# First cross-attention: two normalizations written by ScalarE as scaled identities, with the shift prepared on GpSimd

## The edit

`y` and `z` are no longer written by VectorE. ScalarE writes both as an identity with a scale for each row: `z` with scale `rs`, `y` with scale `rs` and bias `shift`, where shift is 0 - mean * rs. GpSimd makes `moved` (mean * rs) and `shift` by two operations on one column each, right behind the reciprocal square root. In ScalarE's order `norm_x` stands between the copy of the attended values and the copies of the projections, and `norm_y1` is the last stage of a step. GpSimd's `add_row` and TensorE's two transposes wait for ScalarE's semaphores instead of VectorE's; the statistics' buffer `mv` is also held until `moved` has been made.

```diff
--- before.py
+++ after.py
@@ -155,6 +155,7 @@
         y = sb("y", [P, 2, D])
         yT = sb("yT", [P, 2, DC, B])
         qT = sb("qT", [P, 2, DC, B])
+        shift, moved = sb("shift", [P, 2]), sb("moved", [P, 2])
         qb = sb("qb", [P, 2])
         sc = sb("sc", [P, 2, CTX])
         left = sb("left", [P, CTX])
@@ -186,15 +187,15 @@
         s_yT, s_q, s_sc, s_prT, s_av, s_out, s_zT, s_qkv = pe_sems = [
             sem(n) for n in ("yT_ps", "q_ps", "sc_ps", "prT_ps", "av_ps", "out_ps", "zT_ps", "qkv_ps")]
 
-        a_yT, a_q, a_sc, a_ex, a_prT, a_av, a_zT, a_qkv = act_sems = [
-            sem(n) for n in ("yT_sb", "q_sb", "sc_sb", "exp_sb", "prT_sb", "av_sb", "zT_sb", "qkv_sb")]
-
-        d_st, d_mv, d_y, d_top, d_max, d_left, d_pr, d_inv, d_x1, d_st1, d_mv1, d_y1, d_v2, d_z = dve_sems = [
-            sem(n) for n in ("st", "mv_r", "y_r", "top_r", "max_r", "left_r", "pr_r", "inv_r", "x1_r",
-                             "st1_r", "mv1_r", "y1_r", "v2_r", "z_r")]
-
-        g_ve, g_rs, g_row, g_ve1, g_rs1, g_ve2, g_rs2 = pool_sems = [
-            sem(n) for n in ("ve_r", "rs_r", "row_r", "ve1_r", "rs1_r", "ve2_r", "rs2_r")]
+        a_yT, a_q, a_sc, a_ex, a_prT, a_av, a_zT, a_qkv, a_y, a_z = act_sems = [
+            sem(n) for n in ("yT_sb", "q_sb", "sc_sb", "exp_sb", "prT_sb", "av_sb", "zT_sb", "qkv_sb", "y_r", "z_r")]
+
+        d_st, d_mv, d_top, d_max, d_left, d_pr, d_inv, d_x1, d_st1, d_mv1, d_y1, d_v2 = dve_sems = [
+            sem(n) for n in ("st", "mv_r", "top_r", "max_r", "left_r", "pr_r", "inv_r", "x1_r",
+                             "st1_r", "mv1_r", "y1_r", "v2_r")]
+
+        g_ve, g_rs, g_row, g_ve1, g_rs1, g_ve2, g_rs2, g_shift, g_moved = pool_sems = [
+            sem(n) for n in ("ve_r", "rs_r", "row_r", "ve1_r", "rs1_r", "ve2_r", "rs2_r", "shift_r", "moved_r")]
         g_const = sem("g_const_a")
         passed = sem("passed")
 
@@ -301,6 +302,17 @@
                                           bias=col("ln1b", c), scale=col("ln1w", c))
                 last.then_inc(a_zT, 1)
 
+            def norm_x(b):
+                act.wait_ge(g_shift, done(b.s))
+                act.activation(y[0:B, b.u, :], X[0:B, b.s, :], ACT.Identity, bias=shift[0:B, b.u:b.u + 1],
+                               scale=rs[0:B, b.u, 0:1]).then_inc(a_y, 1)
+
+            def norm_y1(b):
+                act.wait_ge(g_rs2, done(b.s))
+                act.wait_ge(d_y1, done(b.s))
+                act.activation(z[0:B, b.u, :], Y1[0:B, b.s, :], ACT.Identity,
+                               scale=rs[0:B, b.u, 2:3]).then_inc(a_z, 1)
+
             def projected(b):
                 act.wait_ge(s_qkv, done(b.s))
                 act.wait_ge(st_v[b.u], b.loaded)
@@ -310,7 +322,7 @@
                 act.copy(V[0:B, b.u, :], ps_qkv[0:B, 3 * B:3 * B + P]).then_inc(a_qkv, 1)
 
             pipeline(act, [(turned_y, 1), (turned_p, -1), (exponent, 0), (turned_z, -3), (query, 1), (attended, -1),
-                           (projected, -3), (scores, 1)])
+                           (norm_x, 2), (projected, -3), (scores, 1), (norm_y1, -2)])
 
         @block.gpsimd
         def _(pool):
@@ -333,11 +345,17 @@
 
             def norm_x(b):
                 rsqrt(0, b, mv[0:B, b.u, 0, 1:2], d_mv, g_ve, g_rs)
+                pool.wait_ge(g_rs, done(b.s))
+                pool.tensor_tensor(moved[0:B, b.u:b.u + 1], mv[0:B, b.u, 0, 0:1], rs[0:B, b.u, 0:1],
+                                   ALU.mult).then_inc(g_moved, 1)
+                pool.wait_ge(g_moved, done(b.s))
+                pool.tensor_tensor(shift[0:B, b.u:b.u + 1], zeros[0:B, 0:1], moved[0:B, b.u:b.u + 1],
+                                   ALU.subtract).then_inc(g_shift, 1)
 
             def add_row(b):
                 if not b.looped and b.s == 0:
                     pool.wait_ge(fold_out, 8)
-                pool.wait_ge(d_y, done(b.s))
+                pool.wait_ge(a_y, done(b.s))
                 pool.tensor_tensor(X[0:B, b.s, :], X[0:B, b.s, :], orow[0:B, :], ALU.add).then_inc(g_row, 1)
 
             def norm_x1(b):
@@ -361,14 +379,9 @@
 
             def aggregate_x(b):
                 dve.wait_ge(d_st, done(b.s))
+                dve.wait_ge(g_moved, reuse(b.s))
                 carry(dve, passed)
                 dve.bn_aggr(mv[0:B, b.u, 0, :], st[0:B, b.u, 0, :]).then_inc(d_mv, 1)
-
-            def norm_x(b):
-                dve.wait_ge(g_rs, done(b.s))
-                dve.tensor_scalar(y[0:B, b.u, :], X[0:B, b.s, :], mv[0:B, b.u, 0, 0:1], rs[0:B, b.u, 0:1],
-                                  ALU.subtract, ALU.mult).then_inc(d_y, 1)
-
 
             def source(b, r):
                 return sc[0:B, b.u, :] if r == 0 else left[0:B, :]
@@ -434,16 +447,9 @@
                 dve.tensor_scalar(v2[0:B, b.u:b.u + 1], mv[0:B, b.u, 1, 1:2], rs[0:B, b.u, 1:2],
                                   rs[0:B, b.u, 1:2], ALU.mult, ALU.mult).then_inc(d_v2, 1)
 
-            def norm_y1(b):
-                dve.wait_ge(g_rs2, done(b.s))
-                dve.wait_ge(d_y1, done(b.s))
-                dve.tensor_scalar(z[0:B, b.u, :], Y1[0:B, b.s, :], rs[0:B, b.u, 2:3], None,
-                                  ALU.mult).then_inc(d_z, 1)
-
-
             pipeline(dve, [(find(0), 0), (residual, -2), (negate, 0), (remove(0), 0), (stats_x1, -2), (find(1), 0),
-                           (aggregate_x1, -2), (remove(1), 0), (norm_x, 2), (find(2), 0), (norm_x1, -2),
-                           (remove(2), 0), (stats_x, 3), (find(3), 0), (norm_y1, -2), (remove(3), 0),
+                           (aggregate_x1, -2), (remove(1), 0), (find(2), 0), (norm_x1, -2),
+                           (remove(2), 0), (stats_x, 3), (find(3), 0), (remove(3), 0),
                            (aggregate_x, 3), (select, 0), (invert, 0)])
 
         @block.tensor
@@ -476,7 +482,7 @@
             pe.wait_ge(ld_qkv, 16)
 
             def turn_y(b):
-                pe.wait_ge(d_y, done(b.s))
+                pe.wait_ge(a_y, done(b.s))
                 for c in range(DC):
                     mm = pe.transpose(ps_yT[:, c * B:(c + 1) * B], y[0:B, b.u, c * P:(c + 1) * P], ident[0:B, 0:B])
                 mm.then_inc(s_yT, 1)
@@ -525,7 +531,7 @@
                 mm.then_inc(s_out, 1)
 
             def turn_z(b):
-                pe.wait_ge(d_z, done(b.s))
+                pe.wait_ge(a_z, done(b.s))
                 for c in range(DC):
                     mm = pe.transpose(ps_z[:, c * B:(c + 1) * B], z[0:B, b.u, c * P:(c + 1) * P], ident[0:B, 0:B])
                 mm.then_inc(s_zT, 1)
```

## The computation

```python
def _layernorm(x, axis=-1, eps=1e-05):
    m = jnp.mean(x, axis=axis, keepdims=True)
    v = jnp.var(x, axis=axis, keepdims=True)
    return (x - m) / jnp.sqrt(v + eps)

# inside the first cross-attention (S 361 context rows, TOP_K 32)
q = query @ Wq.T + bq
k = mem_state @ Wk.T + bk
v = mem_state @ Wv.T + bv
scores = jnp.einsum('btd,bsd->bts', q, k) * scale
vals, idx = jax.lax.top_k(scores, top_k)
scores = masked.at[b_ix, t_ix, idx].set(vals)      # masked is -inf elsewhere
attn = jax.nn.softmax(scores, axis=-1)
return jnp.einsum('bts,bsd->btd', attn, v) @ Wo.T + bo

# the two layers
x = x + _L0_xattn_ref(_layernorm(x), ctx_1024, 32, ...)
x = x + _L0_ffn_ref(_layernorm(x), ...)            # begins with _ln(., ln1_w, ln1_b), then qkv
...
```

## Where the time went without the edit

| what | value |
|---|---|
| time, median of 3 | 939.25 us (938.43 to 941.45) |
| profiled execution, its own time | 936.67 us |
| span of the profiled execution | 934.9 us |
| granted TensorE clock, mean over the span | 0.857 |
| busy over the span: PE, DVE, ACT, POOL | 81%, 59%, 37%, 44% |
| the same in 84 to 92 us, a stretch of this stage | 7.72, 7.85, 4.46, 3.51 us of 8.00 |

### Its profile

How to read it: one execution, slowest core, us unless ns; L and a number is a source line. 1 busy time by engine, 2 the same in 40 slices (tenths; PEclk the granted TensorE clock), 3 DMA queues, 4 the chain that set the end, 5 groups by cost and what they waited for, 6 DMA issues and landing times. The chain is left out here.

```text
span 934.9 us, 18392 instructions
## 1 busy us (share of the span) xinstructions
PE 758.5 (81%) x4868; PEld 625.5 (67%) x4869; DVE 553.1 (59%) x1517; ACT 341.5 (37%) x840; POOL 408.7 (44%) x487
## 2 busy tenths in 40 slices
PE   5799997299874299999999188896943999999991
PEld 4588886133553188888999166674642899999981
DVE  0599996198567456766665156672466556565650
ACT  1345563144332044444442023342720334343440
POOL 5244442253450447777771267751631234343421
PEclk9799999555775589999999669998965999999996
DMA  7233320800015224444410447773621555555542
GB/s 199 64 100 109 110 86 26 49 0 1 28 43 214 65 70 135 135 134 134 134 44 23 118 134 214 214 220 119 236 67 30 147 142 133 142 134 143 133 90 82
DMA packets 71774, 102.83 MB, mean 110 GB/s; under 512 B 23543, under 2 KB 56728, under 8 KB 70680
## 3 DMA queue, kind: packets, MB, share of 16 engines
q1 hardware_dynamic: 58564, 85.12, 30.3%
q0 software_dynamic: 11520, 14.82, 8.5%
q10 hardware_dynamic: 1652, 2.46, 0.8%
HBM read 88.80 MB, written 15.16 MB: 111 GB/s over the span
## 5 line engine op out<-in xcount | busy, mean ns | idle before, releaser
L1206 POOL TENSOR_TENSOR f_lo<-f_raw,f_hi 128x512 fp32r<-128x512 f32 x56 | 88.9, 1598 | 41.8 <-ACT f_hi L1232 41.6
L1279 DVE CAST f_h_hi<-f_g 128x500 fp32r<-128x500 f32 x64 | 42.3, 661 | 63.6 <-ACT f_g L1248 63.5
L1440 POOL DMA_INDIRECT sums<-f_ys,target x28 | 44.1, 1576 | 74.6 <-ACT f_ys L1472 74.6
L1248 ACT ACTIVATE f_g<-f_ps_h 128x500 f32<-128x500 f32 x64 | 37.7, 589 | 102.6 <-PE f_ps_h L1328 102.6
L1346 PE MATMUL f_ps_y<-f_lo,f_h_hi 128*125 128x256 f32 x256 | 72.1, 281 | 0.0
L1346 PE MATMUL f_ps_y<-f_hi,f_h_hi 128*125 128x256 f32 x256 | 71.9, 281 | 0.0
L1346 PE MATMUL f_ps_y<-f_hi,f_h_lo 128*125 128x256 f32 x256 | 71.8, 281 | 0.0
L1585 PE MATMUL f_ps_y<-w_hi,f_h_hi 128*128 x224 | 64.8, 289 | 1.7 <-DVE f_h_lo L1506 1.7
L884 POOL DMA_INDIRECT xs<-tokens,source x28 | 29.3, 1048 | 79.9 <-DVE f_picked L1519 50.5
L1585 PE MATMUL f_ps_y<-w_hi,f_h_lo 128*128 x224 | 62.7, 280 | 0.0
L1585 PE MATMUL f_ps_y<-w_lo,f_h_hi 128*128 x224 | 62.6, 279 | 0.0
(11 more groups left out here) (270 smaller groups left out, 2156.6 us busy)
## 6 DMA issues: line engine op xcount, KB each, us to landing
f_raw<-in_w_f SPq DMA_DIRECT2D x8, 2048.0 KB, 9.2
f_b<-in_be SPq DMA_DIRECT2D x28, 512.0 KB, 3.8
f_raw<-in_w_f SPq DMA_DIRECT2D x16, 512.0 KB, 5.0
ctxT<-in_ctxT SPq DMA_DIRECT2D x16, 361.0 KB
e_ctxT<-in_ctxT SPq DMA_DIRECT2D x16, 361.0 KB, 5.2
ctxN<-in_ctx SPq DMA_DIRECT2D x16, 256.0 KB, 2.8
e_ctxN<-in_ctx SPq DMA_DIRECT2D x16, 256.0 KB
outs<-f_ys SPq DMA_DIRECT2D x8, 500.0 KB
```

The source lines that it names most:

```text
L1206: pool.tensor_tensor(w_lo[:, b.u, c], raw[:, b.u, c], w_hi[:, b.u, c].bitcast(F32), ALU.subtract).then_inc(g_w, 1)
L1248: act.activation(g[:, f % 2, :], ps_h[f % 2][:, 0:N], ACT.Gelu).then_inc(a_g, 1)
L1279: dve.tensor_copy(h_hi[:, f % RING, :], g[:, f % 2, :]).then_inc(d_hh, 1)
L1440: pool.indirect_dma_start(keep.sums, bass.IndirectOffsetOnAxis(ap=keep.target[:, t:t + 1], axis=0), ys[:, t % 2, :], None, bounds_check=ke ...
```

## A guess before measuring

The prediction took VectorE and TensorE, both nearly full, as the bound, with gain only where TensorE waits for VectorE. Gains of 4.5 us less costs of 1.3 us made about -3.2 us, for 936.2 us, range 931.5 to 941.

## On the chip

Run time stayed within half a per cent, down by 0.48%.

| | before | after |
|---|---|---|
| time, median of 20 executions each | 940.43 us (936.94 to 946.96) | 936.29 us (933.38 to 939.39) |
| ratio, with its 95% interval | | 0.9952 (0.9939 to 0.9966) |
| profiled execution, its span | 934.9 us | 934.7 us |
| 84 to 92 us: busy PE, DVE, ACT, POOL | 7.72, 7.85, 4.46, 3.51 us | 8.00, 7.12, 5.78, 4.25 us |

The change makes the kernel faster by about half a per cent, 4.1 us by the medians and 4.5 us by the ratio. The two profiled executions differ by only 0.2 us in span: the one of before happened to be short (936.67 us of its own, under the lowest of the 20).

A forecast was written before the change was run, and what follows sets the result against it.

The forecast's parts named there:

- VectorE and TensorE hold each other up: Where the change acts, both engines are nearly full; VectorE's relief reaches the end only as far as TensorE waits for VectorE.
- The relief of VectorE: Taking y and z from VectorE relieves it of 0.40 + 0.33 us a batch.
- The steady gain: In the steady part TensorE waits for `pr` only 3.1 us in 80 us; the remaining relief becomes idle time of VectorE.
- TensorE's wait of 1.45 us: In one early step, about 0.7 us of TensorE's 1.45 us wait can go.
- the first and last steps together: An estimated gain of 0.7 us at the first and the last step together.
- The norms on ScalarE: Two identities over 256 columns on ScalarE, an estimated 0.45 us each.
- z would be ready ahead of its transpose: z on ScalarE ends near 92.15 us, 0.45 us ahead of TensorE's transpose of it at 92.61.
- The late first norm: At the start, the first transpose waits for one ScalarE norm, a cost of 0.4 us.
- For the end: The last z stands behind three ScalarE copies that begin at 155.56 us, a cost of 0.9 us.
- The sum: Over the whole kernel, -4.5 + 1.3, about -3.2 us, for a likeliest time of 936.2 us.
- The other side: z slips past its reader; TensorE loses 0.3 us in 14 steps instead of gaining 0.2: 942.5 us; chance of slower 0.14.

## Looking back

### Why the prediction came out near the measured time, and where its steps were wrong

The main cause of the gain is not that VectorE has two norms less to do. It is that GpSimd's addition of the bias row to X no longer runs beside VectorE's Y1. Moving that addition alone, by one line of GpSimd's order and with both norms left on VectorE, took Y1 from 711 to 397 ns, the steady step (from one transpose of the selected probabilities, `pr`, to the next) from 7.58 to 7.28 us and the time to 0.9960 (0.9939 to 0.9982) of before; the change gave 0.9952 (0.9939 to 0.9966) with the same step of 7.28 us. In the change the addition is late because it waits for y, and y has become late. No operation of VectorE had waited for GpSimd's roots before the change, so it is not the cause either that GpSimd's second root no longer stands behind the addition when that is moved. What Y1 gives accounts for the steady step; how the whole 4.1 us come about is shown only in part, as said below.

Point by point:

- That VectorE and TensorE hold each other up in this stage, and that the gain ends where TensorE's wait for the selected probabilities (`pr`) ends, was right. All such waits between 60 and 140 us are gone, and the step stops at 7.28 us, with TensorE busy for 60.00 of the 60 us from 80 to 140. With VectorE made busier again by three rows into scratch, which nobody reads, the step rose to 7.89 us and the time to 1.0089.
- The relief of VectorE was put at 0.40 + 0.33 us a batch, the durations of y and z. This step failed. Both stood in gaps between a MAX8 and the MATCH_REPLACE8 that needs its result, or the other way round, and the gap stays when they leave: 0.09 us were won for y and 0.01 us for z. Moving z alone left the step at 7.56 us and the time at 1.0004. The real relief, about 0.4 us a step, came for 0.32 us from an operation that the change doesn't touch and the prediction did not name: Y1, 0.71 us beside the addition and 0.40 us without it.
- Both halves of the change have a part all the same. With y alone moved the step was 7.35 us: the late addition freed Y1, but delayed GpSimd's next reciprocal root, and in every other step z waited 0.27 us for it on VectorE. Once z is on ScalarE it no longer stands in VectorE's way, and the 7.28 us are reached. With both moved, but VectorE writing two rows of the same shapes into scratch, Y1 still took 397 ns and yet the step was 7.58 us and the time 1.0005: where the addition is late because it waits for y, the gain also needs the norms off VectorE. With the addition moved in GpSimd's own order it does not.
- The steady gain was read as 3.1 us from the row of the queue of weight loads, which waits for `pr` in 60 to 140 us. The row of the matmuls' own wait in the same 80 us has 1.7 us, and the steady steps gave 6 x 0.30 = 1.8 us. The wrong row was taken; the term was too large by 1.3 us.
- TensorE's wait of 1.45 us for `pr` in an early step was to lose 0.7 us, and the first and last steps together another 0.7. The early wait was 0.89 us in one trace of after and 1.79 us in the other; that of the last step went from 1.66 to 1.55 us. No gain is shown there but the 0.1 us.
- The norms on ScalarE were put at 0.45 us each; they took 0.60 us for y, with its bias, and 0.50 us for z. That z would be ready ahead of its transpose was right, with 0.14 us left of the forecast 0.45. What was not foreseen: the copy of the transposed y now stands behind z on ScalarE, and TensorE's weight loads wait 0.17 us for it in each step. With the row addition alone moved the step was 7.28 us too, so no price of this wait shows.
- The late first norm was to cost 0.4 us. The first transpose began at 24.91 us instead of 24.21 in the first traces and at 26.04 instead of 24.18 in the second, 0.70 and 1.86 us later; at the sixth transpose of `pr` nothing of it is left. For the end, 0.9 us were forecast from the copies at 155.56 us, which belong to the last z but one, as the stage goes on to about 166 us and not to 158. That z had its transpose wait 0.41 us. The last z began 0.50 us behind its root instead of 0.03 and is 0.16 us longer, about 0.6 us.
- The sum was -3.2 us and the time 936.2 us; measured were -4.1 us and 936.29 us by the medians. (From the 939.25 us of before the sum gives 936.05.) The nearness is partly luck. At the sixth transpose of `pr` the traces of after stood at 77.17 and 78.83 us and those of before at 77.13 and 78.78, so neither the late first norm nor an early gain shows there. At the last transpose they stood at 149.28 and 150.93 against 151.12 and 152.77, 1.84 us earlier, which is the steady term. The rest of the 4.1 us is not accounted for. The next stage's first matmul began at 170.62 and 174.48 us in the two traces of before and at 169.31 and 169.63 us in those of after, 3.1 us earlier in the mean. So 1.2 us lie between the last transpose of `pr` and that matmul, where the single traces differ by more than this among themselves. There the last projection, from the transpose of the last z to the first copy out of PSUM, took 5.02 and 3.95 us before and 3.30 and 3.59 us after. With the bias addition alone moved it took 4.08 us and with y alone moved 5.01 us; with z alone moved it took 3.31 us, and with both moved and two or three rows into scratch 3.30 and 4.61 us. The granted clock in 160 to 164 us was 0.69 in the first trace of before and 1.00 in that of after. Whether z on ScalarE brings this about, or these traces are too few, stays open. A run with the bias addition alone moved began the next stage at 168.68 us. Behind this point the same five traces need 763.4 to 765.4 us to the end of the span, those of after none less than those of before, so nothing was won there.
- The other side, z slipping past its reader in each step, did not come. (Its own terms, 14 steps of 0.3 + 0.2 us above 936.2, give 943.2 us and not 942.5.)

The shared path of VectorE and GpSimd fits what was measured. The Trainium skill's page "SBUF — State Buffer", section "Who interferes with whom", states that a `tensor_scalar` of VectorE that uses both its ports and a GpSimd instruction block each other, the one that starts second waiting for the whole of the other. The traces agree as far as they go: before the change GpSimd's addition began 0.16 us ahead of Y1 and Y1 grew from 0.40 to 0.71 us, and where, with three rows into scratch, one of 0.40 us began 0.01 us ahead of the addition, the addition took 0.96 us in place of 0.73. Both grew by less than what remained of the other operation, Y1 by 0.31 us of 0.57 and the addition by 0.23 us of 0.39, so the block did not last for the whole of the other by these records. Nor did the order of the recorded starts decide alone: with y alone moved, Y1 once began 0.03 us ahead of the addition and took 0.91 us, and the addition its usual 0.72. The measured durations decide what it costs. The addition beside MAX8 or MATCH_REPLACE8 left both at their 0.52 to 0.54 us.

The Trainium skill's page "VectorE: DVE Perf Modes", section "Rules for kernel authors", advises for chained operations of VectorE to keep their count low and not to mind the semaphores. Here the measurement says otherwise: one operation less in each step, with z alone moved, changed the step by 0.02 us, because the next one had to wait for its own input.

### What to carry to other kernels

An operation on a full engine is worth what the chain behind it gets shorter, not its duration: compare the distance of the two dependent instructions around it with that of a pair that has nothing between them. Where an instruction has a longer mean than its twin of the same shape, look at what another engine does at that moment before moving work away; here one line of GpSimd's order gave the gain of a change of three engines. And for what TensorE loses, read the waits of the matmuls (1.7 us here, with 1.8 us won), not those of the weight loads that run ahead of them (3.1 us).

### What was not expected of the hardware

- An instruction that reads the result of the one just before it on VectorE starts 0.67 us behind that one's start (MATCH_REPLACE8 at 86.80, MAX8 at 87.47), where an independent one starts 0.45 us behind a MAX8 (at 87.47, Y1 at 87.92). An independent operation of 0.33 us fits in for 0.01 us.
- The same TENSOR_SCALAR on 100 x 256 elements takes 397 ns alone and 711 ns beside GpSimd's addition; MAX8 and MATCH_REPLACE8 do not change beside it.
- Two executions of the changed kernel differ by 3.25 us in a single step (7.11 and 10.36 us), with a granted clock of 1.00 and 0.56 in 54 to 60 us.
